# Leaving out four in-place additions and subtractions of 2^-40 in each step of a gated delta-rule attention kernel

**Profile.** One profiled execution on the slowest core, in us unless ns is written; L12 is line 12 of the kernel. 1 busy time (PEld: TensorE's weight loads), 2 busy tenths in 40 slices (PEclk: granted clock), 3 DMA queues, 4 the chain that ended last, 5 costly groups with the idle time before them and its releaser, 6 DMA issues. The chain is left out here.

```text
span 9946.0 us, 369852 instructions
## 1 busy us (share of the span) xinstructions
PE 9259.0 (93%) x137172; PEld 6223.8 (63%) x137172; DVE 7394.6 (74%) x13320; ACT 6812.3 (68%) x15797; POOL 3586.7 (36%) x5963
## 2 busy tenths in 40 slices
PE   4799999999999999999999999999999999997888
PEld 2566666666666666666666666666666666663333
DVE  2688888888888888888888888888888888872111
ACT  1677777777777777777777777777777777771111
POOL 0344434444343443443434444443434344440000
PEclk7899999999999999999999999999999999998999
DMA  0211111111111111111111111111111111110000
GB/s 28 52 39 37 39 36 39 37 38 38 36 38 37 39 37 36 38 37 36 39 37 38 38 37 38 36 39 36 39 37 39 36 38 37 37 53 17 8 8 13
DMA packets 514021, 351.68 MB, mean 35 GB/s; under 512 B 63137, under 2 KB 510753, under 8 KB 512817
## 3 DMA queue, kind: packets, MB, share of 16 engines
q1 hardware_dynamic: 511760, 328.31, 13.1%
q0 software_dynamic: 1088, 4.26, 0.1%
HBM read 289.94 MB, written 42.47 MB: 33 GB/s over the span
## 5 line engine op out<-in xcount | busy, mean ns | idle before, releaser
L1188 POOL TENSOR_TENSOR KB<-KB,tot 128x256 f32<-128x256 f32 x1290 | 998.6, 774 | 3904.0 <-PE bank L601 3903.9
L1256 DVE SCALAR_TENSOR_TENSOR acc<-bank,hp,acc 128x510 f32<-128x510 f32 (+2 forms) x2331 | 1714.4, 744 | 75.4 <-ACT hnew L884 11.8
L554 PE MATMUL bank<-hn,w_qkv 128*128 (+1 forms) x3108 | 1524.3, 613 | 3.1 <-issue 2.8
L1318 DVE COPY_PREDICATED BIG<-masks,bank 128x512 f32<-128x512 int32 x1032 | 1040.1, 1008 | 107.7 <-DVE BIG L1318 55.0
L1363 DVE TENSOR_TENSOR invT<-invT,bank 64x128 f32<-64x128 f32 x2576 | 739.9, 287 | 375.3 <-PE bank L652 355.7
L901 ACT ACTIVATE Zm<-bank 64x128 f32<-64x128 f32 x2576 | 703.6, 273 | 387.4 <-PE bank L628 362.1
L1330 DVE TENSOR_TENSOR QKF<-QKF,tot 128x512 f32<-128x512 f32 x1289 | 906.1, 703 | 1.2 <-PE bank L601 1.1
L601 PE MATMUL bank<-QKF,KB 128*64 128x64 f32 x20640 | 888.0, 228 | 0.9 <-DVE QKF L1336 0.6
L667 PE MATMUL bank<-ident,invT 128*128 128x128 f32 x5152 | 798.1, 277 | 75.7 <-DVE invT L1363 71.0
L667 PEld LDWEIGHTS bank<-ident,invT 128*128 128x128 f32 x5152 | 591.7, 141 | 428.9 <-DVE BIG L1318 264.0
L601 PEld LDWEIGHTS bank<-QKF,KB 128*64 128x64 f32 x20640 | 709.4, 137 | 127.6 <-issue 88.9
(11 more groups left out here) (209 smaller groups left out, 20968.7 us busy)
## 6 DMA issues: line engine op xcount, KB each, us to landing
bb<-beta_rows SPq DMA_DIRECT2D x520, 128.0 KB, 4.1
states<-StC SPq DMA_DIRECT2D x288, 128.0 KB, 1.9
w_qkv<-in_L_attn_wk_dram SPq DMA_DIRECT2D x260, 128.0 KB, 2.2
w_qkv<-in_L_attn_wq_dram SPq DMA_DIRECT2D x260, 128.0 KB, 2.2
w_qkv<-in_L_attn_wv_dram SPq DMA_DIRECT2D x260, 128.0 KB, 2.2
StA<-states SPq DMA_DIRECT2D x259, 128.0 KB, 2.1
w_o<-in_L_attn_wo_dram SPq DMA_DIRECT2D x257, 128.0 KB, 2.1
w_fb<-in_L_attn_f_b_dram SPq DMA_DIRECT2D x260, 64.0 KB, 4.0
```

The lines of the kernel that those rows point to most:

```text
L554: mm = eng.matmul(rows(BK["proj_" + "qkv"[n_]]), w_qkv[:, n_, k, :], hn_v[:, k, :, cols], start=(k == 0), stop=(k == KD - 1))
L1188: eng.tensor_tensor(e_, e_, t_.to_broadcast([P, C, P // (2 * m), m]), ALU.mult).then_inc(ev[f"kb_mul{s}"], 1)
L1256: eng.scalar_tensor_tensor(dst, rows(bk)[:, :, 0:BLK - sh], hp[par][:, w_:w_ + 1], dst, ALU.mult, ALU.add).then_inc(ev[("tap_" if t_ < 2 e ...
L1318: eng.copy_predicated(dst, mk, ps).then_inc(ev[f"lvl_e{s}"], 1)
```

**Starting point.**

| What | Before |
|---|---|
| Median time of the runs | 9948.8 us |
| Time of the profiled execution | 9947.83 us |
| Its span | 9946.0 us |
| TensorE busy (PE) | 9259.0 us, 93% |
| VectorE busy (DVE) | 7394.6 us, 74% |
| ScalarE busy (ACT) | 6812.3 us, 68% |
| GpSimd busy (POOL) | 3586.7 us, 36% |
| Granted TensorE clock, mean | 0.973 |

**Computes.**

```python
g = -exp(A_log)[:, None] * softplus(h @ f_a @ f_b + dt_bias)
beta = sigmoid(h @ b_w)
def step(St, inp):
    qt, kt, vt, gt, bt = inp
    St = St * exp(gt)[..., None]
    err = einsum('bhk,bhkv->bhv', kt, St)
    St = St + bt[..., None, None] * kt[..., None] * (vt - err)[..., None, :]
    return St, einsum('bhk,bhkv->bhv', qt, St)
x = x + ga * attn(layernorm(x) * (1 + ca) + sa)
x = x + gb * ffn(layernorm(x) * (1 + cb) + sb)   # ffn: w1, w3, Hadamard, w2
```

**Patch.** The four operations are left out (`round_start` once and `round_qk` three times in a step). The semaphores `qk_init` and `qk_mul` go with them: what waited for `qk_init` now waits for `qk_raw`, and the multiplications of levels 0 to 2 raise `qk_up` themselves. Values of QKF far below 2^-40 are no longer rounded to multiples of a small step, or to zero. Nothing else moves in the order of any engine.

```diff
-ROUND = 2.0 ** -40
...
                     def level(s, j, par):
...
-                            eng.wait_ge(ev["qk_init"], done(j))
+                            eng.wait_ge(ev["qk_raw"], done(j))
...
-                    def round_start(j, pj):
-                        eng.wait_ge(ev["qk_raw"], done(j))
-                        eng.tensor_scalar(QKF[pj][:, :, :, :], QKF[pj][:, :, :, :], ROUND, -ROUND, ALU.add, ALU.add).then_inc(ev["qk_init"], 1)
...
                     def grow_qk(s, j, pj):
...
-                            eng.wait_ge(ev["qk_init"], done(j))
+                            eng.wait_ge(ev["qk_raw"], done(j))
...
-                        eng.tensor_tensor(...).then_inc(ev["qk_mul" if s < ROUNDED else f"qk_up{s}"], 1)
+                        eng.tensor_tensor(...).then_inc(ev[f"qk_up{s}"], 1)
-
-                    def round_qk(s, j, pj):
-                        m = 1 << s
-                        eng.wait_ge(ev["qk_mul"], ROUNDED * (j + PRE) + s + 1)
-                        o2 = QKF[pj][:, :, :, :].rearrange("p f c n -> p (f c) n").rearrange("p c (n two m) -> p c n two m", two=2, m=m)[:, :, :, 1, :]
-                        eng.tensor_scalar(o2, o2, ROUND, -ROUND, ALU.add, ALU.add).then_inc(ev[f"qk_up{s}"], 1)
...
                         if on(i + 2):
-                            round_start(i + 2, par)
-                        if on(i + 2):
                             diagonal(i + 2, par)
...
                             start_inverse_t(i + 2, par)
-                        if on(i + 2):
-                            round_qk(0, i + 2, par)
...
                             grow_qk(1, i + 2, par)
-                        if on(i + 2):
-                            round_qk(1, i + 2, par)
...
                             grow_inverse(1, i + 2, par)
-                        if on(i + 2):
-                            round_qk(2, i + 2, par)
```

More of the change, by code:

```diff
@@ L396, in adaln_kernel @@
             events("dve", " ".join(f"tap_{n_} tap2_{n_}" for n_ in "qkv"))
-            events("dve", "halo_add k_hat z_clip u_minus_r sp_max qk_raw qk_init diag_cp invT0 inv0 St_up0 St_up1 z_g zs_mul")
-            events("dve", "qk_mul " + " ".join(f"qk_up{s}" for s in range(LEVELS - 1)))
+            events("dve", "halo_add k_hat z_clip u_minus_r sp_max qk_raw diag_cp invT0 inv0 St_up0 St_up1 z_g zs_mul")
+            events("dve", " ".join(f"qk_up{s}" for s in range(LEVELS - 1)))
             events("dve", " ".join(f"lvl_e{s}" for s in range(4)))
@@ L411, in adaln_kernel @@
             N_READY = LEVELS + 4
-            ROUNDED = 3
-            many = {"dve": [("tap_q", 2), ("tap_k", 2), ("tap_v", 2), ("qk_mul", ROUNDED)], "pool": [("tot_n", LEVELS - 1)]}
+            many = {"dve": [("tap_q", 2), ("tap_k", 2), ("tap_v", 2)], "pool": [("tot_n", LEVELS - 1)]}
             def done(tile):
@@ L1326, in grow_qk @@
                         else:
-                            eng.wait_ge(ev["qk_init"], done(j))
+                            eng.wait_ge(ev["qk_raw"], done(j))
                         t_ = tot[s][:, :, :].rearrange("p c (n two) -> p (c n) two", two=2)[:, :, 0:1]
                         o_ = merged(QKF[pj][:, :, :, :], s)[:, :, :, 1, :]
-                        eng.tensor_tensor(o_, o_, t_.unsqueeze(1).to_broadcast([P, 2, C * P // (2 * m), m]), ALU.mult).then_inc(ev["qk_mul" if s < ROUNDED else f"qk_up{s}"], 1)
-                    def round_qk(s, j, pj):
-                        m = 1 << s
-                        eng.wait_ge(ev["qk_mul"], ROUNDED * (j + PRE) + s + 1)
-                        o2 = QKF[pj][:, :, :, :].rearrange("p f c n -> p (f c) n").rearrange("p c (n two m) -> p c n two m", two=2, m=m)[:, :, :, 1, :]
-                        eng.tensor_scalar(o2, o2, ROUND, -ROUND, ALU.add, ALU.add).then_inc(ev[f"qk_up{s}"], 1)
+                        eng.tensor_tensor(o_, o_, t_.unsqueeze(1).to_broadcast([P, 2, C * P // (2 * m), m]), ALU.mult).then_inc(ev[f"qk_up{s}"], 1)
                     def start_inverse_t(j, pj):
```

**After the run.** Change in run time: -2.2%.

| | Before | After |
|---|---|---|
| Median time of four executions | 9951.27 us (9948.15 to 9957.26) | 9730.59 us (9720.99 to 9735.48) |
| Ratio after to before, 95% interval | | 0.9776, 0.9764 to 0.9788 |
| Span of the profiled execution | 9946.0 us | 9725.8 us |
| TensorE busy | 9259.0 us | 9201.2 us |
| VectorE busy | 7394.6 us | 6905.9 us |

The kernel is 2.2% faster, 221 us.

The account below looks back on a forecast made before the run. TensorE was taken to set the main loop's pace, its idle 3.3% (about 283 us) the most to regain. Terms of 71 + 57 = 128 us off 9948.8 us gave 9821 us, range 9745 to 9925 us.

Parts of the forecast that it names:

- Most of the VectorE time is off the path: Main loop: of 508 us of VectorE operations removed, most is not on the path that sets the end.
- the first wait: TensorE's transposes of line 667 idle until VectorE has updated the inverse: 71.0 us in all, a third of a microsecond each.
- Which waits vanish: Two TensorE waits for VectorE count: transposes of line 667, 71.0 us, and state products of line 697, 114.8 us.
- the first term: Transposes of line 667: nearly all 71 us of their wait for VectorE's inverse update comes back.
- the second term: State products of line 697: half of their 114.8 us wait, 57 us, comes back through ScalarE's SiLU and copy.
- The ceiling: Both TensorE waits given back in full: 186 us, for a time of 9763 us.
- The clock and the data: Rival: live small values in TensorE's products raise power and lower the loop's clock, costing 170 us, near 9990 us; slower 0.07.

**Why the prediction was right in direction and too small.**

**The cause.** TensorE sets the pace of the loop and waited for VectorE's late results twice in most steps. With only the operation after level 0 left out, the time went from 9960.93 to 9827.5 us, 133 us less; with only the one after level 1 left out, to 9854.38 us, 107 us less. With those two moved to a place where VectorE waits anyway, and the other two in their old places, the kernel took 9732.64 us: all of the gain, with VectorE busy for longer than before (7744.3 against 7394.6 us). So it is where two of the four operations stood that made the 221 us, not VectorE's work.

The place of the one after level 0 did it in two ways. It stands ahead of a result that TensorE waits for, and it runs beside a multiplication of GpSimd. Of its 258 instances in the trace of the kernel before 221 took 1.07 to 1.10 us, and TensorE waited ahead of the transposes behind 217 of these; 37 took some 0.43 us, and TensorE waited behind two, in the first two steps. One of the 37 (VectorE and GpSimd, then the projection and the transposes, 1.82 us from start to start as in the kernel after):

```profile
4261.66 0.43 DVE L1336 TENSOR_SCALAR QKF<-QKF 128x512 f32<-128x512 f32 x1
4261.26 1.54 POOL L1164 TENSOR_TENSOR KB<-kk,a 128x256 f32<-128x256 f32 x1 [2.77 <-PE bank L713]
...
4266.95 1.98 PE L554 MATMUL bank<-hn,w_qkv 128*128 x4
...
4268.77 0.60 PE L667 MATMUL bank<-ident,invT 128*128 128x128 f32 x4
```

The operation starts here 0.65 us behind the start of the projection before it, and 0.64 us behind it in a step where it took 1.10 us, so the step isn't one in which TensorE was late. So the estimate is that at 0.43 us it would have cost next to nothing. The kernel after shows the room: there VectorE itself waits 81.6 us for TensorE ahead of the start of the inverse, 0.32 us a step, against 11.8 us before. This is read from the traces; no run made the operation short.

**Most of the VectorE time is off the path: right.** The prediction counted 508 us of operations by their medians, of which most would be free. They were 475.1 + 176.7 = 652 us, as the median of 428 ns hides the 221 long ones, and those at the start and after level 2 were free. The first is swallowed by VectorE's next wait for TensorE, ahead of the inverse of level 4. That wait is 0.64 us with it and 1.25 us without:

```profile
5027.90 0.69 DVE L1294 TENSOR_SCALAR QKF<-QKF 128x1024 f32<-128x1024 f32 x1
5028.62 0.73 DVE L1300 COPY_PREDICATED BIG<-ident,bank 128x512 f32<-128x512 int32 x1
5029.99 0.58 DVE L1363 TENSOR_TENSOR invT<-invT,bank 64x128 f32<-64x128 f32 x2 [0.64 <-PE bank L652]
```

```profile
5027.54 0.73 DVE L1294 COPY_PREDICATED BIG<-ident,bank 128x512 f32<-128x512 int32 x1
5029.51 0.58 DVE L1351 TENSOR_TENSOR invT<-invT,bank 64x128 f32<-64x128 f32 x2 [1.25 <-PE bank L650]
```

(Before, then after.) The operation after level 2 goes mostly into VectorE's idle time ahead of its copy of level 3: in one step this is 0.26 us with it and 0.87 us without. The prediction set 1.1 us of two operations, the one at the start and the one after level 0, against the first wait. The one at the start did nothing there; the one after level 0 alone lasted 1.1 us. That the sum came out the same was luck.

**Which waits vanish: right.** The transposes waited for the inverse update, and the state products for a copy of ScalarE that follows its SiLU, which had waited for VectorE's halo addition. ScalarE's idle time ahead of the SiLU for that addition fell from 238.4 to 108.0 us, and to 118.6 us with only the operation after level 1 left out. In one step the copy starts 0.54 us behind the start of level 3's products before (5015.65 us), and 0.02 us behind it after (5015.52 us):

```profile
5016.19 0.37 ACT L921 ACTIVATE U<-bank 128x256 f32<-128x256 f32 x1
```

```profile
5015.54 0.37 ACT L919 ACTIVATE U<-bank 128x256 f32<-128x256 f32 x1
```

**The size of the first term: wrong.** The forecast took the 71.0 us that TensorE's rows show as idle ahead of the transposes for the price of that wait. Over the whole trace the time from the last matmul of a projection to the start of the transposes behind it sums to 326.9 us before and 221.3 us after: the wait held 106 us. With only the operation after level 0 left out the kernel was 133 us faster (121 to 155 us by the interval). Some 12 us of that came back at the state products (114.8 to 103.1 us) and 6 us at small products of the inverse (line 652, 11.7 to 5.9 us), which the term didn't have; the rest of the 133 us shows in no row named here. The idle row starts only where the modelled end of the matmul before lies. In one step the transposes start 2.33 us behind the start of the projection before, and 1.82 us after: the wait cost 0.51 us, and its row said 0.35 us. The other 0.16 us stood in the rows as busy time: the projection's row is 1.98 us long in both kernels, and in the one after the transposes start 0.16 us ahead of its end. The rows of the weight loads are nearer the price. Of the transposes, before and then after:

```profile
L667 PEld LDWEIGHTS bank<-ident,invT 128*128 128x128 f32 x5152 | 591.7, 141 | 428.9 <-DVE BIG L1318 264.0 <-issue 147.2
```

```profile
L665 PEld LDWEIGHTS bank<-ident,invT 128*128 128x128 f32 x5152 | 608.1, 141 | 299.6 <-issue 145.5 <-DVE BIG L1312 136.1
```

Their idle time falls by 428.9 - 299.6 = 129 us, where the matmul rows say 68 us. At the state products it falls by 163.8 - 87.3 = 77 us, where the time from the last matmul of the level products to them fell by 80 us (119.4 to 39.0 us). The Trainium skill, page "Perfetto Trace Analysis", section "Tensor Engine Instruction (MATMUL, LD_WEIGHTS)", says that the profiler works out a matmul's end from its size instead of observing it, and the head of the page that matmul busy time is a poor measure because matmuls are pipelined. This case agrees: 60 us of TensorE's busy time in the loop went away with the waits, at the same 137172 matmuls in the kernel and the same granted clock of 0.99.

**The size of the second term: wrong, for two reasons that work against each other.** The forecast took half of the 114.8 us shown at the state products, 57 us; the measured price was 107 us. The half had no row behind it. Of the 114.8 us, 50.8 us are 8 long waits, which stay in the kernel after (48.0 us), so "half a microsecond a step" was too much for an ordinary wait. The 64.0 us of the 216 short waits went away wholly: one operation of 0.43 us covers a gap of 0.32 us. And as above the idle row understates them: from start to start it was 0.39 us in a step where the row said 0.32 us, and 80 us in all.

**The ceiling: wrong.** Both idle rows in full, 186 us, were called the most that could come back. 221 us came back. TensorE's busy time in the loop fell by 60 us (8331.83 to 8271.45 us), and some 23 us were idle rows that the forecast left out (at lines 601 and 652), so the idle rows of two waits are no upper bound. All of TensorE's idle time in the loop, put at 283 us, was not exceeded.

**The clock and the data: right to doubt.** The forecast feared that live small values would lower the granted clock. It is 0.99 in the loop before and after, and with all four operations adding zero, so that the small values are kept, the kernel took 9971.7 us against 9960.93 us, a ratio of 1.0007 (0.9998 to 1.0017).

**What to carry to other kernels.**

Before an operation is left out, look for the next wait on its own engine. If that engine waits soon for the one that sets the pace, the operation is free and its removal brings nothing; if instead the pacing engine waits for something behind it, it costs up to the whole of that wait, and moving it into a known wait is worth as much as deleting it. Take the operation's length from the place where it stands, not from the median of its line: 428 ns was the median here, and the instance that mattered took 1.1 us. Price a wait of TensorE from start to start of the matmuls on either side of it, against the same pair where there is no wait, and not by the idle time in its row, which here held 68 of 106 us.

**What the runs showed of the hardware.**

**VectorE's and GpSimd's operations became longer beside each other.** The same addition on 128 x 512 elements takes 428 ns by the median and up to 1104 ns. In the kernel before 233 of the 774 begin while GpSimd's multiplication of line 1164 runs. 221 of these take 1.07 to 1.10 us and end 0.28 to 0.32 us after that multiplication; the other 12 take 0.43 us, and in five of them it is GpSimd's multiplication that takes 1.54 us. A long one after level 0 (VectorE, then GpSimd, both by the timeline):

```profile
5001.02 1.10 DVE L1336 TENSOR_SCALAR QKF<-QKF 128x512 f32<-128x512 f32 x1
...
5000.62 1.19 POOL L1164 TENSOR_TENSOR KB<-kk,a 128x256 f32<-128x256 f32 x1 [2.77 <-PE bank L713]
5001.77 0.82 POOL L1177 TENSOR_TENSOR tot<-a 128x256 f32<-128x256 f32 x1
```

It ends at 5002.12 us, 0.31 us after GpSimd's multiplication (5001.81 us), and GpSimd's next operation lasts 0.82 us, where it lasts 0.61 us in the kernel after, with no such operation beside it (773 and 611 ns in the mean). The two operations moved in front of the gated output took 0.85 and 1.52 us, each beside two GpSimd operations. The Trainium skill, page "SBUF — State Buffer", section "Who interferes with whom", says that VectorE's `tensor_scalar` can run in a mode that holds a pair of ports shared with GpSimd, and that whoever comes second is held up for the whole instruction. The trace agrees as far as the overlap and the lengths go; no run here took GpSimd's operation away to show it by itself.

**The price of a wait of TensorE is above its idle row**: by the medians of the trace 0.48 us against 0.32 us behind a projection of 512 columns, 0.39 us against 0.32 us behind products of 64 columns.
